# The inverse roots of eleven norms: one power on GpSimd in place of a logarithm and an exponential on ScalarE

## What was changed

The function `root_of` leaves ScalarE's list, with its eleven calls and the semaphore `act_link`. A function of the same name stands on GpSimd's list and takes `v ** -0.5` in one instruction. The scratch tile holds `v` itself and no longer minus half of it, and the middle step of the Newton refinement multiplies by -0.5 as well.

```diff
+        var_of = sb("var_of", [P, NG, 5, G], F32)
+        minus_half = sb("minus_half", [P, G], F32)
...
@@ ScalarE: the function and its eleven calls go
-            def root_of(what, g, some=slice(0, G)):
-                row = ("ln0", "ln1", "ln2", "ln3", "lang").index(what.split()[0])
-                k = r_at(what, g)
-                eng.wait_ge(var_ready, k + 1)
-                src = half_var[:, g, row, some] if row < 4 else sq_h[:, :]
-                eng.activation(ln_v[:, g, row, some], src, ACT.Ln, scale=-2.0).then_inc(act_link, 1)
-                eng.wait_ge(act_link, k + 1)
-                eng.activation(r0[:, g, row, some], ln_v[:, g, row, some], ACT.Exp, scale=-0.5).then_inc(r0_ready, 1)
...
@@ VectorE
             def refine(...):
                 eng.wait_ge(r0_ready, r_at(what, g) + 1)
                 link(eng.tensor_tensor(r_t[:, g, row, some], r0[:, g, row, some], r0[:, g, row, some], ALU.mult))
-                link(eng.tensor_tensor(r_t[:, g, row, some], r_t[:, g, row, some], source, ALU.mult))
+                link(eng.scalar_tensor_tensor(out=r_t[:, g, row, some], in0=r_t[:, g, row, some], scalar=-0.5,
+                                              in1=var_of[:, g, row, some], op0=ALU.mult, op1=ALU.mult))
...
-                eng.tensor_scalar(half_var[:, g, layer, :], mv[:, g, layer, :, 1], eps, -0.5, ALU.add,
-                                  ALU.mult).then_inc(var_ready, 1)
+                eng.tensor_scalar(var_of[:, g, layer, :], mv[:, g, layer, :, 1], eps, None, ALU.add).then_inc(var_ready, 1)
...
@@ GpSimd
+            eng.memset(minus_half[:, :], -0.5)
...
+            def root_of(what, g, some=slice(0, G)):
+                row = ("ln0", "ln1", "ln2", "ln3", "lang").index(what.split()[0])
+                if r_at(what, g) == 0:
+                    eng.wait_ge(const_set, 6)
+                eng.wait_ge(var_ready, r_at(what, g) + 1)
+                eng.tensor_tensor(r0[:, g, row, some], var_of[:, g, row, some], minus_half[:, some],
+                                  ALU.pow).then_inc(r0_ready, 1)
...
-            for layer, g, some in ((0, 0, (0, 1, 2)), (0, 1, (0, 1)), (1, 0, (0, 1, 2)), (0, 1, (2,))):
-                for b in some:
-                    sum_rest(layer, g, b)
+            for b in range(G - 1):
+                sum_rest(0, 0, b)
+            root_of("ln0", 0)
+            sum_rest(0, 1, 0)
+            sum_rest(0, 1, 1)
+            for b in range(G - 1):
+                sum_rest(1, 0, b)
+            root_of("ln1", 0)
+            sum_rest(0, 1, 2)
+            root_of("ln2", 0)
             h_rows(0)
+            root_of("ln0", 1)
             for b in ROWS:
                 sum_rest(1, 1, b)
+            root_of("ln1", 1)
+            root_of("ln2", 1)
             h_rows(1)
             for g in range(NG):
                 gravity_rows(g)
+                root_of("lang", g)
                 lang_rows(g)
                 gravity_kernel(g)
                 both_kernels(g)
+            root_of("ln3", 0)
             output(0, (2, 3))
+            root_of("ln3", 1, HALVES[0])
             output(1, (1,))
+            root_of("ln3 end", 1, HALVES[1])
```

More of the change, by code:

```diff
@@ L153, in gnn_kernel @@
         mv = sb("mv", [P, NG, 4, G, 2], F32)
-        half_var = sb("half_var", [P, NG, 4, G], F32)
-        ln_v = sb("ln_v", [P, NG, 5, G], F32)
+        var_of = sb("var_of", [P, NG, 5, G], F32)
+        minus_half = sb("minus_half", [P, G], F32)
         r0 = sb("r0", [P, NG, 5, G], F32)
@@ L164, in gnn_kernel @@
         sq = sb("sq", [P, NG, 2, G], F32)
-        sq_h = sb("sq_h", [P, G], F32)
         deg = sb("deg", [P, 2, G], F32)
@@ L281, in gnn_kernel @@
         dve_link = sem("dve_link")
-        act_link = sem("act_link")
         var_ready = sem("var_ready")
@@ L1131, in _ @@
             xw_split(1, 2)
-            root_of("ln0", 0)
             weights_split(1, 0)
@@ L1138, in _ @@
                 sum_split(1, 0, b)
-            root_of("ln1", 0)
             weights_split(2, 0)
@@ L1142, in _ @@
             sum_split(0, 1, 3)
-            root_of("ln2", 0)
             h_rows(0)
-            root_of("ln0", 1)
             ht_split(0, 0)
@@ L1155, in _ @@
             yt_split(GRAV, 0, 2)
-            root_of("ln1", 1)
             yt_split(GRAV, 0, 3)
@@ L1162, in _ @@
             yt_split(LANG, 0, 1)
-            root_of("ln2", 1)
             yt_split(LANG, 0, 2)
@@ L1169, in _ @@
             gravity(0)
-            root_of("lang", 0)
             u_split(0, 2)
@@ L1186, in _ @@
             gravity(1)
-            root_of("lang", 1)
             rectify(1)
@@ L1190, in _ @@
             u_split(1, 1)
-            root_of("ln3", 0)
             u_split(1, 2)
@@ L1197, in _ @@
             deviations(1)
-            root_of("ln3", 1, HALVES[0])
             deviations(2)
             deviations(3)
-            root_of("ln3 end", 1, HALVES[1])
             output(1, (3,), "ln3 end")
@@ L1569, in two_sums, with refine @@
                 measure(layer, g, b + 1)
-            def refine(row, what, g, source, some=slice(0, G)):
+            def refine(row, what, g, some=slice(0, G)):
                 eng.wait_ge(r0_ready, r_at(what, g) + 1)
                 link(eng.tensor_tensor(r_t[:, g, row, some], r0[:, g, row, some], r0[:, g, row, some], ALU.mult))
-                link(eng.tensor_tensor(r_t[:, g, row, some], r_t[:, g, row, some], source, ALU.mult))
+                link(eng.scalar_tensor_tensor(out=r_t[:, g, row, some], in0=r_t[:, g, row, some], scalar=-0.5,
+                                              in1=var_of[:, g, row, some], op0=ALU.mult, op1=ALU.mult))
                 return eng.scalar_tensor_tensor(out=rstd[:, g, row, some], in0=r_t[:, g, row, some], scalar=1.5,
@@ L1596, in norm @@
             def norm(layer, g):
-                link(refine(layer, f"ln{layer}", g, half_var[:, g, layer, :]))
+                link(refine(layer, f"ln{layer}", g))
                 shift_of(layer, g).then_inc(norm_ready, 1)
             def norm_weights(layer, g):
-                refine(layer, f"ln{layer}", g, half_var[:, g, layer, :]).then_inc(norm_ready, 1)
+                refine(layer, f"ln{layer}", g).then_inc(norm_ready, 1)
                 eng.wait_ge(norm_ready, r_at(f"ln{layer}", g) + 1)
@@ L1659, in norms_of_lang @@
                 diagonal_sums(LANG, g)
-                eng.tensor_scalar(sq_h[:, :], sq[:, g, 1, :], NORM_EPS * NORM_EPS / 2, -1.0, ALU.max,
+                eng.tensor_scalar(var_of[:, g, 4, :], sq[:, g, 1, :], NORM_EPS * NORM_EPS / 2, 2.0, ALU.max,
                                   ALU.mult).then_inc(var_ready, 1)
@@ L1670, in refine_lang @@
             def refine_lang(g):
-                link(refine(4, "lang", g, sq_h[:, :]))
+                link(refine(4, "lang", g))
                 eng.tensor_copy(r_t[:, g, 4, 0:1], rstd[:, g, 4, 0:1]).then_inc(norm_ready, 1)
@@ L1718, in last_variance @@
                 eng.wait_ge(dev_done, half.stop)
-                eng.tensor_scalar(half_var[:, 1, 3, half], dev_sum[:, half], -0.5 / N, -0.5 * LN_EPS, ALU.mult,
+                eng.tensor_scalar(var_of[:, 1, 3, half], dev_sum[:, half], 1.0 / N, LN_EPS, ALU.mult,
                                   ALU.add).then_inc(var_ready, 1)
             def last_norm(what, half):
-                link(refine(3, what, 1, half_var[:, 1, 3, half], half))
+                link(refine(3, what, 1, half))
                 eng.tensor_tensor(nmr[:, 1, 3, half], neg_mean[:, half], rstd[:, 1, 3, half],
```

## The program it belongs to

```python
def _layernorm(x, axis=-1, eps=1e-05):
    m = jnp.mean(x, axis=axis, keepdims=True)
    v = jnp.var(x, axis=axis, keepdims=True)
    return (x - m) / jnp.sqrt(v + eps)

x = _layernorm(x + _L0_gnn_ref(x, adj, L0_gnn_bias))
x = _layernorm(x + _L1_gnn_ref(x, adj, adj, L1_gnn_bias))
x = _layernorm(x + _L2_gnn_ref(x, adj, adj, L2_gnn_bias))
x = _layernorm(x + _L3_gnn_ref(x, adj, L3_gnn_W_lang, ...))
# in _L3_gnn_ref:
zn = z_l / jnp.maximum(jnp.linalg.norm(z_l, axis=-1, keepdims=True), EPS)
A_l = jnp.maximum(jnp.einsum('bnd,bmd->bnm', zn, zn), 0.0) * not_eye
```

## The kernel as it stood

| | |
|---|---|
| median of 3 runs | 319.29 us (319.19 to 352.71) |
| profiled execution, its span on the slowest core | 320.0 us |
| spans of the 8 cores | 310.3 to 320.0 us |
| DVE, ACT, POOL busy | 249.0, 154.1, 147.7 us |

### Its profile

How to read it: one execution, slowest core, us unless ns; L and a number is a source line. 1 busy time by engine, 2 the same in 40 slices (tenths; PEclk the granted TensorE clock), 3 DMA queues, 4 the chain that set the end, 5 groups by cost and what they waited for, 6 DMA issues and landing times.

```text
span 320.0 us, 5678 instructions; the slowest of 8 cores (310.3 to 320.0 us)
## 1 busy us (share of the span) xinstructions
PE 272.5 (85%) x2076; PEld 181.7 (57%) x2076; DVE 249.0 (78%) x612; ACT 154.1 (48%) x311; POOL 147.7 (46%) x193
## 2 busy tenths in 40 slices
PE   0369999999999969999997999782897997899980
PEld 0247777777767749998655555221445473466430
DVE  0898899899999402995998878998789658657984
ACT  2575776766766642102642754433532444222263
POOL 2467777877757945701903497712050112000521
PEclk9979999999999996999997999996799998999996
DMA  6978646546444040006000000000000000000033
GB/s 155 342 226 308 227 134 203 193 142 219 165 133 133 0 131 3 3 8 256 2 2 3 0 2 0 0 2 0 1 0 3 0 2 0 0 2 0 3 121 141
DMA packets 7580, 26.13 MB, mean 82 GB/s; under 512 B 896, under 2 KB 1024, under 8 KB 5632
## 3 DMA queue, kind: packets, MB, share of 16 engines
q1 hardware_dynamic: 7552, 25.76, 24.2%
HBM read 23.66 MB, written 2.10 MB: 80 GB/s over the span
## 4 chain that ended last, share of the span: by engine, by line
PE 51%; DVE 32%; ACT 7%; DMA 5%; issue 3%; POOL 1%; SPq 0%; DVEq 0%; ACTq 0%
PE bank L489 9%; PE bank L481 7%; PE bank L491 5%; PE bank L468 5%; PE bank L494 5%; PE bank L470 5%; PE bank L469 5%; PE bank L492 4%; DVE ss L1211 4%; DVE arena L1627 3%; DMA o_sb<-x_turned 3%; DVE stats L1562 3%; DMA y_f<-W_O_turned 2%; DVE ws_hi L1305 2%; DVE arena L1240 2%
## 5 line engine op out<-in xcount | busy, mean ns | idle before, releaser
L489 PE MATMUL bank<-arena 128*128 128x512 f16 (+3 forms) x256 | 72.1, 307 | 3.5 <-DVE arena L1240 3.5
L491 PE MATMUL bank<-arena 128*128 128x384 f16 (+1 forms) x192 | 53.9, 281 | 0.0
L494 PE MATMUL bank<-arena 128*128 128x384 f16 (+1 forms) x192 | 53.8, 280 | 0.0
L481 PE MATMUL bank<-ident,y_f 128*128 128x128 f32 x256 | 40.2, 283 | 13.4 <-POOL y_f L1908 13.4
L492 PE MATMUL bank<-arena 128*128 128x128 f16 x256 | 50.8, 224 | 0.0
L897 ACT ACTIVATE arena<-bank 128x512 f16<-128x512 f32 x64 | 37.7, 593 | 25.6 <-PE bank L481 25.5
L1211 DVE TENSOR_REDUCE ss<-t_sb 128x8 f32<-128x1024 f32 x32 | 38.7, 1214 | 14.0 <-ACT t_sb L886 14.0
L1240 DVE TENSOR_TENSOR arena<-bank,arena 128x512 f16<-128x512 f32 x64 | 42.4, 680 | 5.0 <-ACT arena L897 5.0
L481 PEld LDWEIGHTS bank<-ident,y_f 128*128 128x128 f32 x256 | 31.3, 147 | 14.2 <-issue 13.4
L468 PE MATMUL bank<-arena 128*128 128x512 f16 (+1 forms) x100 | 31.9, 335 | 2.2 <-DVE arena L1619 0.9
L492 PEld LDWEIGHTS bank<-arena 128*128 128x128 f16 x256 | 25.7, 101 | 13.3 <-issue 0.4
(11 more groups left out here) (274 smaller groups left out, 674.7 us busy)
## 6 DMA issues: line engine op xcount, KB each, us to landing
o_sb<-x_turned SPq DMA_DIRECT2D x3, 1024.0 KB, 9.6
t<-x_turned SPq DMA_DIRECT2D x3, 1024.0 KB, 6.2
wg_both<-x_turned SPq DMA_DIRECT2D x3, 1024.0 KB, 5.6
wl_both<-x_turned SPq DMA_DIRECT2D x3, 1024.0 KB, 6.1
h_sb<-x_turned SPq DMA_DIRECT2D x3, 1024.0 KB, 5.6
arena<-x_own SPq DMA_DIRECT2D x2, 1024.0 KB, 6.4
h_sb<-x_turned SPq DMA_DIRECT2D x2, 512.0 KB, 6.8
o_sb<-L_gnn_W_grav SPq DMA_DIRECT2D x1, 1024.0 KB, 5.9
```

Source lines behind the costliest of these rows:

```text
L481: last = eng.transpose(XT_BANK[n % len(XT_BANK)][:, c], xn_f[:, b, c], ident[:, :])
L489: last = eng.matmul(S_BANK[t][:, r], hi[:, c], hi[:, r], start=first, stop=False)
L491: eng.matmul(S_BANK[t][:, off], hi[:, c], lo[:, off], start=False, stop=False)
L494: last = eng.matmul(S_BANK[t][:, off], lo[:, c], hi[:, off], start=False, stop=False)
```

## A guess before measuring

It took a chain of short steps between TensorE, ScalarE and VectorE to bound the kernel from about 187 us on. The sum was 319.3 - 2.0 + 0.5 + 0.2 = 318.0 us, range 315.5 to 321.5.

## On the chip

New time over old: 1.0075, so slower.

The kernel after the change takes 321.5 us (median of 10 runs, 320.60 to 323.68), the kernel before 320.19 us in the same comparison. The ratio is 1.0075, with a 95% interval of 1.004 to 1.011: slower, by 1.3 to 3.5 us, and within 2%. Three of the ten runs of the kernel before (336.8 to 352.7 us) fell in a slower state of the chip, and the ratio and its interval leave them out.

A forecast was written before the change was run, and what follows sets the result against it.

The forecast's parts named there:

- What bounds the stage: From about 187 us on: a chain of short steps between TensorE, ScalarE and VectorE; one wait can count in full.
- What leaves ScalarE's list: Three evictions behind roots on ScalarE can run before the variance is ready; up to 3.0 us go, about 2.0 counted.
- The length of the power: On GpSimd a 128x4 power takes 0.3 to 0.6 us, against about 0.4 us for ScalarE's pair; nearly even.
- The first root: On GpSimd it stands behind three subtractions ending at 198.00; VectorE began with the old root at 197.51; costs about 0.5 us.
- The end: At the end of the kernel, with its root in the open, 0.2 us more may be lost.
- The way to the other side: A 128x4 power takes 1.5 to 2 us, VectorE waits about 1 us at each of eleven; about 328 us; chance 0.10.

## Looking back

### Why the prediction was wrong

A stretch, here, is the time on VectorE from one root's variance to the next root's; each is given as the median of the eight cores.

*What bounds the stage.* The prediction said that the stage of the roots is a chain of short steps on which a single wait can count in full. That was right for most: where VectorE came to wait 0.53 and 0.54 us for a root with nothing else changed, the stretch grew by 0.61 and 0.62 us. But it does not hold for each: a wait of 0.39 us cost nothing.

*What leaves ScalarE's list.* Right in kind. Three evictions stood behind a root whose variance was not ready, and VectorE idled 1.00 us for each. They now run ahead, and the three stretches behind those roots are shorter by 0.47, 0.34 and 0.37 us. The prediction counted 2.0 us for this; it was 1.2. Part was lost as predicted. In the first of the three it went to the wait for the power: with a 0.2 us product in the power's place this stretch was 0.35 us shorter again. The second and third were not a hundredth shorter with the product, so VectorE's wait of 0.39 us for the power in the second cost nothing; TensorE was busy there without a break after the change (9.95 of 9.95 us).

*The length of the power: the step that failed.* The prediction took "0.3 to 0.6 us for a power of 128x4", an estimate from a product of 0.19 us, and concluded that it was nearly even with ScalarE's 0.4 us pair, and covered by an eviction of 0.69 us. The power takes 1.01 to 1.03 us alone and up to 1.39 us beside VectorE's work on the profiled core, and 0.70 us for 128x2. That is over the cover, and VectorE idled for a root eight times of eleven, 5.2 us in all, where it did not idle for one before. This is the main cause of the slowdown, and it was isolated: with a product of the same shape, on the same engine, in the same place and with the same waits, in 0.20 us (0.57 us at two of the eleven places), the kernel took 318.1 us (0.9954 of before, 0.9921 to 0.9987) instead of 321.5, and the idling fell to 1.3 us. That kernel leaves out the true root and shows only what the length costs. That its time is also the forecast 318.0 us is in part chance: the forecast counted 2.0 us of savings and a root of 0.3 to 0.6 us.

*The first root.* The prediction saw that it stands behind three subtractions on GpSimd and charged 0.5 us. The stretch grew by 1.1 to 1.7 us, 1.65 on the median. On all eight cores 1.1 to 1.2 us of it is the power, which starts only when the subtractions are over. Another 0.5 us, on five of the eight cores, is TensorE's clock, which the prediction did not think of: TensorE idled 2.5 us for VectorE in place of 1.35, and on those five its granted clock then fell from 1.00 to 0.50 for 3.4 us. It fell in this stretch on none of the eight cores before the change, nor with the product. That the longer idling brought the fall is likely but not shown, as three cores idled as long and kept their clock. The place behind the subtractions costs little by itself: about 0.3 us of the stretch's growth is left with the 0.2 us product, and with the power moved ahead of the third subtraction the kernel took 321.9 us (1.0076 of before), the same as with it behind. VectorE's first small step of the refinement then met that subtraction and was held until it was over, 1.12 us for a step of 0.16 us.

*The end.* 0.2 us was charged for the last root in the open. The last stretch grew by 0.6 us, and by 0.2 us with the product, so most of it is again the power's length.

*What was not seen.* From lang of group 1 to ln3 of group 0 the kernel lost 1.0 us, more than the wait for the power. VectorE first waits 0.54 us for it. Then the last step of the refinement begins at 298.52, inside a masking product on GpSimd that began at 298.33, and lasts until that is over: 1.12 us for a step of 0.16 us. Timelines of VectorE and GpSimd of the kernel after:

```profile
298.13 0.16 DVE L1551 TENSOR_TENSOR r_t<-r 128x4 f32<-128x4 f32 x1 [0.54 <-POOL r L1988]
298.32 0.16 DVE L1552 SCALAR_TENSOR_TENSOR r_t<-r_t,var_of 128x4 f32<-128x4 f32 x1
298.52 1.12 DVE L1554 SCALAR_TENSOR_TENSOR rstd<-r_t,r 128x4 f32<-128x4 f32 x1
```

```profile
297.07 1.02 POOL L1988 TENSOR_TENSOR r<-var_of,minus_half 128x4 f32<-128x4 f32 x1
298.33 1.29 POOL L2012 TENSOR_TENSOR arena<-arena,adj_off 128x512 f32<-128x512 f32 x1 [0.23 <-ACT arena L1063]
```

Before the change the refinement was over before the masking product began, and a later step of 0.17 us was caught instead, for 0.74 us:

```profile
299.01 0.74 DVE L1678 TENSOR_SCALAR deg_c<-deg 128x4 f32<-128x4 f32 x1
...
298.46 1.26 POOL L2025 TENSOR_TENSOR arena<-arena,adj_off 128x512 f32<-128x512 f32 x1 [1.36 <-ACT arena L1075]
```

With the product in place of the power the stretch is back at 8.76 us.

*The way to the other side.* The prediction named it: a power too long for its cover eats the three savings. It set 1.5 to 2 us and 328 us as its price, with a chance of 0.10 for more than 2%. The mechanism came true at 1.0 us, where it costs 0.75%, and the measured 321.5 us lies on the upper edge of the range of 315.5 to 321.5; the kernel became slower where a gain of 1.3 us was forecast.

*The sum as it should have been.* Shorter stretches behind the three roots 1.2 us, and 0.2 us between the two halves of the last norm; against them 1.65 us (0.5 of it the clock, on five of eight cores), 0.39 and 0.61 us at the first three roots, 1.0 us around lang of group 1, 0.6 us at ln3 and 0.6 us at the end. That is 3.5 us, at the upper end of the 1.3 to 3.5 us of the measured interval; one stretch, whose length spreads by over 1 us with TensorE's clock in every kernel, is left out of the sum. The gain lies with the three roots that had held up an eviction: with those alone on GpSimd, the kernel took 317.5 us (0.9928 of before, 0.9897 to 0.9959). Their stretches account for 1.07 of these 2.3 us, and the rest stays open.

### What to carry to other kernels

An operation that no row of a profile has should be priced as unknown, and the prediction should say at what length its cover runs out: here at 0.5 to 0.75 us (the waits of 0.26 to 0.54 us taken from powers of 1.0 us), and the power took 1.0. Moving a small step to an engine with idle time paid here only where the old engine's list held something ready behind it. Elsewhere the new step cost whatever of its length was not covered by other work on the engine that needs it; look at each of the places by itself. Two engines that hold each other up, as VectorE and GpSimd did here, must be read together: an earlier start on one may only move the wait. And where a late step leaves TensorE idle, read its granted clock afterwards on every core: the price may be more than the wait.

### What the runs showed of the hardware

- On GpSimd a `tensor_tensor` with `pow` in float32 took 1.01 to 1.03 us for 128x4 and 0.69 to 0.70 us for 128x2 undisturbed, a product 0.20 and 0.19 us for the same shapes. Beside VectorE's work a power of 128x4 took 1.37 to 1.39 us and a product 0.56 or 0.57. From the two sizes, a power costs, by estimate, about 0.16 us per element of a partition over some 0.38 us, while the product hardly depends on the size here.
- A short VectorE instruction with two SBUF inputs that meets one on GpSimd ends when the other ends: 196.90 against 196.87 us in one case, 299.64 against 299.62 in another. One with a single SBUF input was held too: the `tensor_scalar` of 128x4 that took 0.74 us ended at 299.75, GpSimd's product at 299.72. VectorE's evictions from PSUM kept their 0.68 to 0.69 us beside a running power. The Trainium skill, "SBUF — State Buffer", section "SBUF: two separate sides", calls the pair of ports that VectorE and GpSimd share an exclusive lock, held for the whole instruction, and names VectorE operations with two SBUF inputs among those that take it; the trace agrees with both.
- The Trainium skill, "GPSIMD Engine Reference", section "3.1 Elementwise — side-by-side cycle accounting", prices elementwise work on GpSimd by the element, at about twice VectorE's time for a long addition. No run here has that size; for the power, this case's 1.02 us against 0.20 us for a product shows that the operation matters as much as the count.
- The pair of a logarithm and an exponential on ScalarE, 0.20 us each and 0.44 us from start to end, was the cheaper root: less than half of one power.
- TensorE's granted clock fell from 1.00 to 0.50 (2.4 to 1.2 GHz) for 3.4 us on five of eight cores, soon after TensorE had idled for 2.5 us, and a 128x512 matmul then took 0.63 us in place of 0.38. The stretch was 0.5 us longer there than on the three cores that had idled as long and kept 1.00.
